# Folding the second half's norm into a made weight product, and moving the FFN weight clamp to GpSimd

## The chip, the cores and the metric

One Trainium2 chip, 8 cores, one program on all of them: core b computes sequence b of a batch of 8, with the same weights. Nothing is exchanged between cores. The metric is the device time of the slowest core in microseconds, the median of several executions. Engines are named TensorE (PE in the profile), VectorE (DVE), ScalarE (ACT), GpSimd (POOL) and SyncE (SP).

## The reference, cut to what matters

One decoder layer on x of shape (8, 256, 256), context of 77 rows, 16 heads of 16 dimensions:

```python
x = x + self_attention(layernorm(x), Wq, Wk, Wv, Wo)        # hyperbolic distances
x = x + cross_attention(layernorm(x), ctx, Wq, bq, Wk, bk, Wv, bv, Wo, bo)
x = x + ffn(layernorm(x), w1, conv_w, conv_b, w2)

# in cross_attention
q = (queries @ Wq + bq)                  # queries = layernorm(x), no scale and shift
A = softmax(scale * q k^T)               # scale = 1/sqrt(16), bq is not zero here

# in the ffn: both weights are rounded to three values
scale = 1.0 / clip(mean(abs(w)), 1e-05)
wq    = clip(round(w * scale), -1, 1) / scale
```

All data are fp32 in and out.

## The kernel before, in words

A core's 256 tokens are two halves of 128 (tt = 0 and 1), each with its tokens on the 128 partitions. Features are two blocks of 128 (k). The program is one hand-written list of instructions for each engine (the blocks from line 997 on); each engine works its list in order, and `wait_ge` on semaphores ties them together. An instruction that waits holds back everything behind it on its engine.

Self-attention is done in eight groups (query half x four heads). Groups 0 to 3 belong to half 0, 4 to 7 to half 1. ScalarE makes the weights of a group (`act_weights`), `pe_pv` multiplies them with V. Then, for each half: `pe_ob` transposes the outputs (OT), `dve_z` normalises them (Z), `pe_zT` and `dve_zT` make Z's transpose ZT, and `pe_y` adds ZT x Wo to x, which `pe_residual` put into the bank before. `y_bank(tt)` then holds the new x of that half, still in PSUM.

Cross-attention starts from it, for each half: `dve_moments` (L228, L234, L236) gives mean and variance, `pool_rstd` (L246) the reciprocal root on GpSimd, `dve_normalise` (L251) XN, `pe_exT` and `dve_exT` (L644) its transpose EXNT, `pe_qx` (L420) the product with XWq, `dve_qx` (L649) adds the bias and gives QX. `pe_sx` (L433) makes the scores of four heads (b = 0 to 3), each block in bank b of pA; `dve_max` (L654) and `dve_less_max` (L659) subtract the row maximum, `act_px` (L903) takes the exponential, `pe_pT` (L440) transposes it into the same bank b of pA, `act_pT` (L911) or `dve_pT` (L671) copies it out, and `pe_xo` (L453) multiplies with the values. Since scores of half 1 lie in the banks of half 0's transposes, `pe_sx(1, b)` waits for the copy of block b of half 0.

TensorE's list around the change, from L1234: ob(0), residual, zT(0), y(0), residual(1), warm-up matmuls, pv(4), exT(0), pv(5), qx(0), pv(6), pv(7), sx(0, all), ob(1), zT(1), y(1), pT(0,0), pT(0,1), exT(1), pT(0,2), qx(1), pT(0,3), sx(1, all), xo(0, all), warm-up, pT(1, all), xo(1, all). `pe_warm` is matmuls whose result nobody reads.

The FFN weights lie in Wst, 2048 columns a partition for each of two. `pool_wround` (L831, GpSimd) scales them and adds a large constant so that they are rounded, `dve_wcut` (L837, VectorE, four instructions of 1024 columns) clamps them, `pool_wput` (L843, GpSimd) takes the constant away and converts. GpSimd's list there: reciprocal root of half 0, wround twice, `pool_taps` (L986, three instructions), reciprocal root of half 1, wait for the clamps, wput twice, the two roots of the FFN norm. `pool_abs` (L809, L811, L814) belongs to the mean of the weights, early in the program.

A matmul on fp32 shows as two instructions (passes) in the profile, a transpose as one.

Of the kernel before, what the change touches and what calls it, by code (L numbers as in the profile page):

```python
# [63 lines left out]
def layer(nc, x, ctxT, wqk, wv, wo, xwq, xbqk, xwkv, xbv, xwo, xbo, w1, cw, cb, w2, ident_d, parity_d, out):  # L64
    with ExitStack() as stack:
# [17 lines left out]
        Wv, Wo = sb("Wv", [P, DK, D]), sb("Wo", [P, DK, D])  # L83
# [39 lines left out]
        EXNT = sb("EXNT", [P, TT, DK, P])  # L123
# [3 lines left out]
        def late(first, n, form="p c -> p c", **sizes):  # L127
# [50 lines left out]
        c_set, e_set, id_made = sem("c_set"), sem("e_set"), sem("id_made")  # L178
# [18 lines left out]
            sem(s) for s in ("x1b_made", "exT_full", "exT_read", "qx_full", "qx_read", "sx_full", "mx_made", "sx_read", "px_made"))  # L197
        pT_full, xo_full, ox_put, xb_full, rx_made, zx_made, zxT_full, yx_full, x2_made = (
# [128 lines left out]
        def pe_group(pe, m):  # L327

            qh, c = divmod(m, NG)
            if qh == 0:  # L330
                for chunk in (("QK", c), ("INV", c // 2)):
                    chunk_read(pe, CHUNKS.index(chunk))
# [59 lines left out]
        def pe_kv(pe):  # L392

            pe.wait_ge(ctx_in, 16 * 5)
# [17 lines left out]
        def pe_exT(pe, tt):  # L412
            pe.wait_ge(norms["E"]["xn"], tt + 1)
            pe_transposes(pe, pB[2 + tt][:, 0:D], XN, tt).then_inc(exT_full, 1)

        def pe_qx(pe, tt):
            pe.wait_ge(exT_read, tt + 1)
            for o in range(DK):
                for k in range(DK):
                    last = pe.matmul(pB[2 + tt][:, D + o * P:D + (o + 1) * P], XWq[:, k, o * P:(o + 1) * P], EXNT[:, tt, k, :], start=(k == 0), stop=(k == DK - 1))  # L420
            last.then_inc(qx_full, 1)

        def pe_sx(pe, tt, b):
# [5 lines left out]
            else:  # L429
                pe.wait_ge(pT_read[b % 2], b // 2 + 1)  # L430
            rows = slice(ROW * b, ROW * (b + 1))
            for o in range(DK):
                last = pe.matmul(pA[:, b, o * 2 * NS:(o + 1) * 2 * NS], QX[rows, tt, o, :],  # L433
                                 KX[rows, o].rearrange("p e s -> p (e s)"), start=True, stop=True)
            last.then_inc(sx_full, 1)

        def pe_pT(pe, tt, b):
            pe.wait_ge(px_made, NG * tt + b + 1)
            for j in range(G):
                last = pe.transpose(pA[0:NS, b, j * P:(j + 1) * P], PX[:, tt, G * b + j, :], ident[:, :])  # L440
# [169 lines left out]
        def dve_kv(v):  # L610

            v.wait_ge(kv_full, 1)
            for o in range(DK):
# [720 lines left out]
```

## Time and profile before

| | |
|---|---|
| median of 3 executions | 101.76 us (101.46 to 105.37) |
| the profiled execution | 101.63 us |
| its span, slowest core (core 4) | 99.7 us |
| spans of the eight cores | 98.0 to 99.7 us |
| busy, of the span: PE, DVE, ACT, POOL | 77%, 74%, 62%, 36% |

The span runs from the first to the last instruction of a core. A view "in order of time" gives start, duration, engine, line, operation, what is written and read, how many instructions were merged into the row and, in brackets, how long the engine sat idle before it and for whom it waited. The chain in order of time is the sequence of work that ended last, each piece released by the one before it.

### The profile page before, as it was taken

The page shows a single profiled execution, that of the slowest core. Times are in us where ns is not written, and L with a number is a line of the kernel's source. Part 1 is how long each engine was busy: PE and PEld are TensorE (multiplying, and loading weights), DVE is VectorE, ACT ScalarE, POOL GpSimd, SP SyncE. Part 2 cuts the span into 40 slices and gives each one's busy share as a digit, 9 for nine tenths or more (in the row PEclk, how much of TensorE's full clock was granted, in tenths as well). Part 3 has the DMA queues.
Part 4 walks back from the last instruction along what each step waited for, and adds up shares of the span by engine and source line. Part 5 has one row for each costly group of instructions (what it writes and reads, how often), then busy time and mean ns, then how long its engine had stood idle before and what let it go on. Part 6 is the DMA issues. An engine that isn't in the chain of part 4 may idle for free.

```text
span 99.7 us, 1907 instructions; the slowest of 8 cores (98.0 to 99.7 us)
## 1 busy us (share of the span) xinstructions
PE 76.7 (77%) x752; PEld 56.2 (56%) x752; DVE 73.9 (74%) x165; ACT 61.9 (62%) x84; POOL 36.0 (36%) x36
## 2 busy tenths in 40 slices
PE   0089989949688449995879678999798679997680
PEld 0043467839577349872538456776476258883450
DVE  0430586995999999999969589889854839996751
ACT  5030596689689999999998235437706771951440
POOL 7151004999999800000069932000940400000220
PEclk9999999985555555599999985999999999999999
DMA  1969998960000000000000000000000000000003
GB/s 33 224 167 283 373 298 251 254 56 7 0 0 7 0 0 3 7 0 0 0 3 7 0 0 0 0 0 7 0 0 0 0 0 0 0 0 7 0 0 105
DMA packets 4752, 5.21 MB, mean 52 GB/s; under 512 B 1083, under 2 KB 3976, under 8 KB 4744
## 3 DMA queue, kind: packets, MB, share of 16 engines
q1 hardware_dynamic: 4456, 4.90, 19.3%
q10 hardware_dynamic: 288, 0.20, 0.6%
q8 instruction: 6, 0.10, 0.4%
q14 instruction: 2, 0.02, 0.1%
HBM read 4.83 MB, written 0.26 MB: 51 GB/s over the span
## 4 chain that ended last, share of the span: by engine, by line
PE 27%; issue 19%; POOL 18%; DMA 13%; DVE 13%; ACT 5%; SPq 2%; DVEq 1%; POOLq 0%
DMA Wst<-in_w 13%; POOL U L978 9%; PE pB L524 5%; POOL S L809 4%; DVE MX L654 3%; POOL S L814 2%; POOL S L811 2%; PE pB L420 2%; PE pB L257 2%; PE pA L476 2%; PE pB L548 2%; PE pA L509 2%; PE pA L440 2%; PE pB L365 2%; PE pA L433 2%
## 5 line engine op out<-in xcount | busy, mean ns | idle before, releaser
L345 PE MATMUL pA<-QKT 20*128 20x128 f32 x80 | 5.7, 424 | 5.2 <-DVE U L601 3.9
L978 POOL TENSOR_TENSOR U<-S,R 128x1024 f32<-128x1024 f32 x4 | 9.3, 2368 | 0.0
L345 PEld LDWEIGHTS pA<-QKT 20*128 20x128 f32 x80 | 4.3, 291 | 6.5 <-DVE U L601 4.8
L898 ACT ACTIVATE U<-S 128x2048 f32<-128x2048 f32 (+1 forms) x5 | 7.7, 1567 | 0.3
L246 POOL TENSOR_TENSOR Ers<-Eve,minus_half 128x1 f32<-128x1 f32 x2 | 1.1, 554 | 18.8 <-DVE Eve L236 18.8
L894 ACT ACTIVATE S<-U 128x2048 f32<-128x2048 f32 x4 | 7.6, 1903 | 0.2
L257 PE MATMUL pB<-ident,XN 128*128 128x128 f32 x8 | 2.5, 408 | 6.4 <-DVE XN L703 5.3
L843 POOL TENSOR_SCALAR W<-Wst 128x2048 bf16<-128x2048 f32 x2 | 3.8, 1897 | 8.4 <-DVE Wst L837 8.4
L776 POOL TENSOR_TENSOR S<-S,E 128x512 f32<-128x512 f32 x1 | 1.3, 1267 | 15.1 <-ACT E L951 15.1
L809 POOL TENSOR_SCALAR S<-Wst 128x1024 f32<-128x1024 f32 x1 | 3.6, 3634 | 8.4 <-DMA Wst<-in_w 8.4
L903 ACT ACTIVATE R<-R 128x308 f32<-128x308 f32 x8 | 3.5, 456 | 4.9 <-DVE R L659 4.9
L275 PE MATMUL pB<-Wqk,XNT 128*128 128x512 f32 x8 | 6.2, 934 | 0.0
L365 PE MATMUL pB<-U,V 128*32 128x128 f32 x128 | 5.8, 337 | 0.0
L591 DVE TENSOR_SCALAR U<-pA 128x1024 f32<-128x1024 f32 x4 | 4.9, 1217 | 1.2 <-PE pA L345 1.2
L440 PE MATMUL pA<-ident,R 128*77 128x128 f32 x32 | 5.5, 316 | 0.2
L911 ACT ACTIVATE PXT<-pA 77x512 f32<-77x512 f32 x6 | 3.5, 589 | 3.4 <-PE pA L440 3.4
L524 PE MATMUL pB<-U,S 128*128 128x256 f32 x24 | 5.5, 379 | 0.0
L556 DVE TENSOR_REDUCE NRM<-R 128x32 f32<-128x512 f32 x2 | 1.4, 686 | 5.4 <-ACT R L853 5.4
L440 PEld LDWEIGHTS pA<-ident,R 128*77 128x77 f32 x32 | 4.4, 174 | 1.5 <-ACT R L903 1.3
L257 PEld LDWEIGHTS pB<-ident,XN 128*128 128x128 f32 x8 | 1.1, 187 | 7.4 <-issue 5.0
L884 ACT ACTIVATE S<-U 128x1024 f32<-128x1024 f32 x4 | 4.2, 1053 | 1.4 <-DVE U L601 1.3
L365 PEld LDWEIGHTS pB<-U,V 128*32 128x32 f32 x128 | 4.6, 133 | 0.9 <-ACT U L898 0.4
(179 smaller groups left out, 224.1 us busy)
## 6 DMA issues: line engine op xcount, KB each, us to landing
Wst<-in_w SPq DMA_DIRECT2D x2, 1024.0 KB, 11.9
Wqk<-in_wqk SPq DMA_DIRECT2D x2, 256.0 KB, 5.0
XWkv<-in_xwkv SPq DMA_DIRECT2D x1, 512.0 KB
X<-in_x SPq DMA_DIRECT2D x1, 256.0 KB, 3.1
Wv<-in_wv SPq DMA_DIRECT2D x1, 256.0 KB, 7.1
Wo<-in_wo SPq DMA_DIRECT2D x1, 256.0 KB, 6.0
XWq<-in_xwq SPq DMA_DIRECT2D x1, 256.0 KB, 5.6
XWo<-in_xwo SPq DMA_DIRECT2D x1, 256.0 KB, 6.3
```

The lines of the kernel that those rows point to most:

```text
L257: last = pe.transpose(bank[:, k * P:(k + 1) * P], src[:, tt, k * P:(k + 1) * P], ident[:, :])
L275: last = pe.matmul(pB[2 + tt][:, :], XNT[:, k, tt * P:(tt + 1) * P], Wqk[:, k, :], start=(k == 0), stop=(k == DK - 1))
L345: last = pe.matmul(banks[:, i, o:o + P], left[rows, kt * P:(kt + 1) * P], QKT[rows, c, 1, qh * P:(qh + 1) * P], start=True, stop=True)
L365: last = pe.matmul(pB[0][ROW * i:ROW * (i + 1), g * P:(g + 1) * P], V[:, kt, G * g + i, :], w[:, i, kt, :], start=(kt == 0), stop=(kt == T ...
L440: last = pe.transpose(pA[0:NS, b, j * P:(j + 1) * P], PX[:, tt, G * b + j, :], ident[:, :])
L524: last = pe.matmul(conv_bank(c), TAP[:, k, 2 * CONV_PAIRS.index(i) + c % 2, :], HC[:, c, k:k + T], start=(k == 0), stop=(k == TAPS - 1))
L591: v.tensor_scalar(group_of(U, m), inverses(m), RMAX, -2.0, ALU.min, ALU.mult).then_inc(rm_made, 1)
L809: g.tensor_scalar(half, part, 0.0, -2.0, ALU.min, ALU.mult).then_inc(abs_step, 1)
L884: a.activation(S[:, m, :], U[:, m, :], ACT.Sqrt)
L894: a.activation(S[:, m:m + n, :], U[:, m:m + n, :], ACT.Ln, bias=bias, scale=scale).then_inc(ln_made, n)
L898: a.activation(U[:, m:m + n, :], S[:, m:m + n, :], ACT.Exp, scale=-1.0 if m in ONE_ROOT else -2.0).then_inc(w_made, n)
L978: e.tensor_tensor(U[:, m, :], a[:, m, :], b[:, m, :], ALU.add).then_inc(made, 1)
```

## The change

For half 1 alone, the norm of the cross-attention is no longer applied to the tokens.

- XWq is centred in place: the sum of its rows (a product with ones, `pe_xq_sum`) divided by 256 is subtracted (`dve_centre_xq`). A product with it takes the token's mean away by itself.
- WoXq = Wo x XWq is made on the chip: `pe_woT` transposes Wo, `act_woT` copies it, `pe_wx` multiplies in two pieces, which lie in one bank, and `act_wx` copies each before the next is made.
- The query of half 1 is then XWq x (the input's transpose, XNT, made at the start) + WoXq x ZT, four products for each of two blocks (`pe_qx_sums`), plus the bias times the standard deviation (`pe_qx_bias`, with BQ, the bias row made at the start, and STD, the identity scaled by the deviation). It is the query times the deviation; `act_px` divides by it in the exponential's scale (`escale`).
- GpSimd makes deviation, reciprocal root and escale in `pool_std`, in place of `pool_rstd` for half 1.
- The first score block of half 1 has bank pB[0] for itself; the others and the transposes move one bank down. TensorE's list now has sx(1, b) in turn with pT(0, b + 1).
- Clamping the FFN weights goes from VectorE to GpSimd, two instructions of 2048 columns, the first ahead of `pool_std`, the second behind it.
- The small transfer bqk goes from SyncE's queue to ScalarE's.

```diff
+        def pe_woT(pe):
+            for k in range(DK):
+                for j in range(DK):
+                    o = (k * DK + j) * P
+                    last = pe.transpose(pA[:, 2, o:o + P], Wo[:, j, k * P:(k + 1) * P], ident[:, :])
+            last.then_inc(wot_full, 1)
+        def pe_xq_sum(pe):
+            pe.wait_ge(c_set, 3)
+            for k in range(DK):
+                last = pe.matmul(pA[:, 3, 0:D], ones[:, :], XWq[:, k, :], start=(k == 0), stop=(k == DK - 1))
+            last.then_inc(xq_sum, 1)
+        def pe_wx(pe, i):
+            if i == 0:
+                pe.wait_ge(wot_read, 1)
+                pe.wait_ge(xq_centred, DK)
+                pe.wait_ge(qx_read, DK)
+            else:
+                pe.wait_ge(wx_read, 1)
+            for k in range(DK):
+                last = pe.matmul(pB[2][:, i * D:(i + 1) * D], WoT[:, k, i * P:(i + 1) * P], XWq[:, k, :], start=(k == 0), stop=(k == DK - 1))
+            last.then_inc(wx_full, 1)
+        def pe_qx_sums(pe):
+            pe.wait_ge(zT_read, TT)
+            pe.wait_ge(wx_read, DK)
+            for o in range(DK):
+                cols = slice(o * P, (o + 1) * P)
+                for k in range(DK):
+                    pe.matmul(qx_bank(1, o), XWq[:, k, cols], XNT[:, k, P:2 * P], start=(k == 0), stop=False)
+                for k in range(DK):
+                    pe.matmul(qx_bank(1, o), WoXq[:, k, cols], ZT[:, 1, k, :], start=False, stop=False)
+        def pe_qx_bias(pe):
+            pe.wait_ge(std_put, 1)
+            for o in range(DK):
+                last = pe.matmul(qx_bank(1, o), BQ[:, o * P:(o + 1) * P], STD[:, :], start=False, stop=True)
+            last.then_inc(qx_full, 1)
+        def sx_bank(tt, b):
+            if tt == 1 and b == 0:
+                return pB[0]
+            return pA[:, b - tt, :]
...
+                if b == 2:
+                    pe.wait_ge(wot_read, 1)
+                if b == 3:
+                    pe.wait_ge(xq_centred, DK)
+            elif b:
+                pe.wait_ge(pT_read[(b - 1) % 2], (b - 1) // 2 + 1)
...
+        def dve_centre_xq(v):
+            v.wait_ge(xq_sum, 1)
+            for k in range(DK):
+                v.scalar_tensor_tensor(out=XWq[:, k, :], in0=pA[:, 3, 0:D], scalar=-1.0 / D, in1=XWq[:, k, :], op0=ALU.mult, op1=ALU.add).then_inc(xq_centred, 1)
+        def dve_std(v):
+            v.wait_ge(std_made, 1)
+            v.tensor_scalar(STD[:, :], ident[:, :], estd[:, :], None, ALU.mult).then_inc(std_put, 1)
...
-        def dve_wcut(v, i, n):
-            v.wait_ge(w_scaled[i], 1)
-            half = Wst[:, i, n * FH:(n + 1) * FH]
-            v.tensor_scalar(half, half, ROUND - 1.0, ROUND + 1.0, ALU.max, ALU.min).then_inc(w_cut[i], 1)
+        def pool_wcut(g, i):
+            g.wait_ge(w_scaled[i], 1)
+            g.tensor_scalar(Wst[:, i, :], Wst[:, i, :], ROUND - 1.0, ROUND + 1.0, ALU.max, ALU.min).then_inc(w_cut[i], 1)
...
+        def pool_std(g):
+            n = norms["E"]
+            g.wait_ge(half_set, 1)
+            g.wait_ge(n["vareps"], TT)
+            g.tensor_tensor(estd[:, :], n["ve"][:, 1:2], half[:, :], ALU.pow).then_inc(std_made, 1)
+            g.tensor_tensor(n["rs"][:, 1:2], n["ve"][:, 1:2], minus_half[:, 1:2], ALU.pow).then_inc(n["rstd"], 1)
+            g.wait_ge(n["rstd"], TT)
+            g.tensor_scalar(escale[:, :], n["rs"][:, 1:2], HD ** -0.5, None, ALU.mult).then_inc(escale_made, 1)
...
GpSimd's list
             pool_taps(g)
-            pool_rstd(g, "E", (1,))
-            g.wait_ge(w_cut[1], 2)
+            pool_wcut(g, 0)
+            pool_std(g)
+            pool_wcut(g, 1)
...
ScalarE's list
+            act_woT(a)
             act_ot(a, 1)
-            for bs in ((0, 1), (2, 3)):
-                for b in bs:
-                    act_px(a, 0, b)
-                for b in bs:
-                    act_pT(a, 0, b)
-            for b in range(NG):
+            act_wx(a, 0)
+            act_px(a, 0, 0)
+            act_wx(a, 1)
+            act_px(a, 0, 1)
+            act_px(a, 0, 2)
+            act_pT(a, 0, 0)
+            act_px(a, 0, 3)
+            act_pT(a, 0, 1)
+            act_pT(a, 0, 2)
+            act_px(a, 1, 0)
+            act_pT(a, 0, 3)
+            for b in range(1, NG):
                 act_px(a, 1, b)
...
VectorE's list
             dve_qx(v)
+            dve_centre_xq(v)
             dve_max(v, 0, 0)
...
             dve_moments(v, "E", (1,))
+            dve_max(v, 0, 3)
+            dve_std(v)
+            dve_less_max(v, 0, 3)
             dve_x1b(v, 1)
-            dve_max(v, 0, 3)
-            dve_normalise(v, "E", 1)
-            dve_less_max(v, 0, 3)
-            dve_exT(v, 1)
-            for n in range(2):
-                dve_wcut(v, 0, n)
-            dve_qx(v, 1)
-            dve_wcut(v, 1, 0)
+            dve_qx_folded(v)
             dve_softmax(v, 1)
-            dve_wcut(v, 1, 1)
...
TensorE's list
             pe_residual(pe, y_bank(1), X, 1)
-            pe_warm(pe, 2, pA[:, 3, :], ident_b)
+            pe_woT(pe)
             pe_pv(pe, NG)
-            pe_exT(pe, 0)
+            pe_xq_sum(pe)
+            pe_exT(pe)
...
             pe_ob(pe, 1)
+            pe_wx(pe, 0)
             pe_zT(pe, 1)
+            pe_wx(pe, 1)
             pe_y(pe, 1)
-            for b in (0, 1):
-                pe_pT(pe, 0, b)
-            pe_exT(pe, 1)
+            pe_pT(pe, 0, 0)
+            pe_qx_sums(pe)
+            pe_qx_bias(pe)
+            pe_sx(pe, 1, 0)
+            pe_pT(pe, 0, 1)
+            pe_sx(pe, 1, 1)
             pe_pT(pe, 0, 2)
-            pe_qx(pe, 1)
+            pe_sx(pe, 1, 2)
             pe_pT(pe, 0, 3)
-            for b in range(NG):
-                pe_sx(pe, 1, b)
+            pe_sx(pe, 1, 3)
```

## Rows read from the trace of the kernel before

**Rows 1.** The page's first part: busy us, share of the span, instructions

```profile
PE 76.7 (77%) x752; PEld 56.2 (56%) x752; DVE 73.9 (74%) x165; ACT 61.9 (62%) x84; POOL 36.0 (36%) x36
```

**Rows 2.** The chain in order of time, core 4: start us, us, what

```profile
58.42 1.40 PE pB L388 x4
...
63.21 1.12 PE pB L420 x8
64.33 0.02 issue
64.35 0.62 DVE QX L649 x2
...
66.70 0.39 DVE R L659
...
69.18 1.10 PE pA L440 x8
70.28 1.34 PE pB L453 x32
```

**Rows 3.** All of GpSimd in order of time: start us, us, engine, line

```profile
16.39 3.63 POOL L809 TENSOR_SCALAR S<-Wst 128x1024 f32<-128x1024 f32 x1 [8.42 <-DMA Wst<-in_w]
20.11 2.36 POOL L811 TENSOR_TENSOR S<-S,Wst 128x1024 f32<-128x1024 f32 x1
...
51.36 3.93 POOL L831 TENSOR_SCALAR Wst<-Wst,wrec 128x2048 f32<-128x2048 f32 x2
55.25 3.05 POOL L986 TENSOR_TENSOR S<-ident,CW 128x512 f32<-128x512 f32 x3
60.77 0.55 POOL L246 TENSOR_TENSOR Ers<-Eve,minus_half 128x1 f32<-128x1 f32 x1 [2.46 <-DVE Eve L236]
69.71 3.76 POOL L843 TENSOR_SCALAR W<-Wst 128x2048 bf16<-128x2048 f32 x2 [8.40 <-DVE Wst L837]
77.59 0.55 POOL L246 TENSOR_TENSOR Frs<-Fve,minus_half 128x1 f32<-128x1 f32 x1 [4.12 <-DVE Fve L236]
```

**Rows 4.** Instructions in order of time, several stretches of core 4

```profile
8.20 0.50 PEld L275 LDWEIGHTS pB<-Wqk,XNT 128*128 128x128 f32 x2 [1.46 <-DMA Wqk<-in_wqk]
...
48.72 1.13 PE L388 MATMUL pA<-Wo,ZT 128*128 128x256 f32 x4 [0.38 <-DVE ZT L640]
...
52.00 0.44 PE L257 MATMUL pB<-ident,XN 128*128 128x128 f32 x2 [0.69 <-DVE XN L251]
...
55.25 0.60 ACT L907 ACTIVATE OT<-pB 128x512 f32<-128x512 f32 x1 [0.83 <-PE pB L365]
...
55.91 0.66 PE L373 MATMUL pB<-ident,OT 128*128 128x128 f32 x4
55.92 0.86 DVE L654 TENSOR_REDUCE MX<-pA 128x4 f32<-128x308 f32 x2 [1.12 <-PE pA L433]
...
59.60 1.91 PE L440 MATMUL pA<-ident,R 128*77 128x128 f32 x8
...
60.60 0.41 DVE L636 TENSOR_TENSOR X1B<-pB,bo 128x256 f32<-128x256 f32 x1
...
65.02 1.27 PE L433 MATMUL pA<-KX,QX 32*128 32x154 f32 x16 [0.27 <-DVE QX L649]
...
66.21 1.10 PE L453 MATMUL pB<-PXT,VX 77*32 77x128 f32 x32
...
67.25 0.60 PE L264 MATMUL pB<-ident_b 128*128 128x512 bf16 x2
```

**Rows 5.** Stretch 58 to 62 us, cores 4 and 0; PEclk stands after POOL

```profile
core 4: us, PE busy (x) PEld busy (x) DVE busy (x) ACT busy (x) POOL busy (x), PEclk, DMA share, GB/s
58.00:62.00 4.00, 3.14 (x13) 2.52 (x13) 3.70 (x11) 1.79 (x4) 0.85 (x2) 0.65 0.00 0
...
58.00:62.00 4.00, 2.66 (x21) 2.12 (x20) 3.78 (x11) 2.49 (x6) 0.55 (x1) 1.00 0.00 0
```

**Rows 6.** Groups by form, 50 to 72 us: busy us, mean ns of one

```profile
L837 DVE TENSOR_SCALAR Wst<-Wst 128x1024 f32<-128x1024 f32 x4 | 2.7, 684 | 0.0
```

**Rows 7.** Line L809 on cores 6 and 1: min/median/max ns, starts

```profile
L809 POOL TENSOR_SCALAR S<-Wst x1: 3637/3637/3637, 15.7 to 15.7; 128x1024 f32<-128x1024 f32 x1
...
L809 POOL TENSOR_SCALAR S<-Wst x1: 3634/3634/3634, 17.2 to 17.2; 128x1024 f32<-128x1024 f32 x1
```

More of the change, by code:

```diff
@@ L82, in layer @@
         Wqk = sb("Wqk", [P, DK, 2 * D])
-        Wv, Wo = sb("Wv", [P, DK, D]), sb("Wo", [P, DK, D])
+        Wv, Wo, WoT = (sb(s, [P, DK, D]) for s in ("Wv", "Wo", "WoT"))
+        WoXq = sb("WoXq", [P, DK, D])
+        BQ = sb("BQ", [P, D])
+        half = sb("half", [P, 1])
         XWq, XWo = sb("XWq", [P, DK, D]), sb("XWo", [P, DK, D])
@@ L122, in layer @@
         X1B = sb("X1B", [P, TT, D])
-        EXNT = sb("EXNT", [P, TT, DK, P])
+        EXNT = sb("EXNT", [P, DK, P])
+        estd, escale = sb("estd", [P, 1]), sb("escale", [P, 1])
+        STD = sb("STD", [P, P])
         QX = sb("QX", [P, TT, DK, P])
@@ L329, in pe_group @@
             qh, c = divmod(m, NG)
+            if m == 0:
+                pe.wait_ge(bq_read, 1)
             if qh == 0:
@@ L410, in pe_wtot, with pe_bq @@
             last.then_inc(w_tot, 1)
[L412 to L417, printed above, removed]
+        def pe_bq(pe):
+            pe.wait_ge(bq_in, 16)
+            for o in range(DK):
+                last = pe.matmul(pA[:, 1, o * P:(o + 1) * P], bqk[:, 0, o:o + 1].broadcast_to([P, P]), ident[:, :], start=True, stop=True)
+            last.then_inc(bq_full, 1)
@@ L418, in pe_qx, with qx_bank @@
+        def qx_bank(tt, o):
+            if tt == 0:
+                return pB[2][:, D + o * P:D + (o + 1) * P]
+            return pB[3 - o][:, D:D + P]
+        def pe_qx(pe):
+            pe.wait_ge(exT_read, 1)
             for o in range(DK):
                 for k in range(DK):
-                    last = pe.matmul(pB[2 + tt][:, D + o * P:D + (o + 1) * P], XWq[:, k, o * P:(o + 1) * P], EXNT[:, tt, k, :], start=(k == 0), stop=(k == DK - 1))
+                    last = pe.matmul(qx_bank(0, o), XWq[:, k, o * P:(o + 1) * P], EXNT[:, k, :], start=(k == 0), stop=(k == DK - 1))
@@ L423, in pe_sx @@
+        def pe_qx_bias(pe):
+            pe.wait_ge(std_put, 1)
+            for o in range(DK):
+                last = pe.matmul(qx_bank(1, o), BQ[:, o * P:(o + 1) * P], STD[:, :], start=False, stop=True)
[4 more added lines that the diff above has]
+            return pA[:, b - tt, :]
         def pe_sx(pe, tt, b):
@@ L439, in pe_pT @@
             for j in range(G):
-                last = pe.transpose(pA[0:NS, b, j * P:(j + 1) * P], PX[:, tt, G * b + j, :], ident[:, :])
+                last = pe.transpose(pT_bank(tt, b)[:, j * P:(j + 1) * P], PX[:, tt, G * b + j, :], ident[:, :])
             last.then_inc(pT_full, 1)
@@ L1032, in _ @@
             g.memset(plus_round[:, :], ROUND).then_inc(c_set, 1)
+            g.memset(half[:, :], 0.5).then_inc(half_set, 1)
             g.wait_ge(id_in, 16)
```

68 lines of the change are left out of this document (46 added, 22 removed).

## The prediction

> **What bounds the kernel now.** The page's first part [rows 1] comes first: no engine is busy for more than 77% of the span, so the end is set by a chain through several engines, and totals decide nothing. The chain in order of time [rows 2] is read next, in the stretch the change rewrites. In the second half of the tokens (tt=1) the attention output projection y(1) runs on TensorE from 58.42 to 59.82; then follow statistics, the reciprocal root on GpSimd, normalise, transposes and the query product (63.21 to 64.33), the query copy QX (ready at 64.97), scores, softmax, the last eight transposes of exponentials (69.18 to 70.28) and the value products. From y(1)'s end to QX is 5.15 us. It is this piece the change wants to shorten. Third, the list of all GpSimd instructions [rows 3]: it is idle from 58.3 to 60.8 and from 61.3 to 69.7, so it seems to have room. Last, single instructions between 48 and 70 us, for durations and for who is late [rows 4].
>
> The profiled execution took 101.63 us with a span of 99.7 (1.9 us lie around it); the median is 101.76. The sum is made against 101.63, and the 0.13 between them is under what I can forecast.
>
> **Head of the program.** The bias row needs four TensorE passes and a ScalarE copy before the first projections. TensorE waits there for a weight transfer, 1.46 us of idle weight load at 8.20 [rows 4], and four passes of 128 columns take about 0.6 us (eight took 1.12 [rows 2]). Moving the small bias transfer to ScalarE's queue delays only a table load that is not needed until 5.8. Cost nothing; without the cover 0.6 us.
>
> **Weight product, first piece.** The four transposes of Wo stand where two warm-up matmuls stood, and cost as much: four transposes took 0.66 [rows 4]. The column sum of XWq is four passes of 256 columns, like y(0), which took 1.13 with its drain, so about 1.0 back to back. Ahead of the transposes at 52.00 TensorE was idle for 0.69 [rows 4], so 0.3 to 0.4 sticks out and pushes everything behind it, since TensorE then runs without a gap to 56.6. Centring XWq on VectorE, two passes of 256 columns at about 0.42, lies in its 1.12 us wait ahead of the first maximum [rows 4]; the last first-half score block, which now waits for it, loses at most 0.1. The copy of the transposed Wo (512 columns, 0.60 like OT) fits ScalarE's 0.83 idle before OT [rows 4].
>
> **Weight product, second piece.** wx(0) starts behind the transposes of OT, which end at 56.57 + 0.35 = 56.9, and takes 1.0, to 57.95; the transposes of Z that stood at 57.47 wait for it. wx(1) waits for ScalarE's copy of wx(0), because both lie in one bank: about 0.4 for 256 columns (512 took 0.60), so wx(1) runs 58.45 to 59.45. y(1) is queued behind it and starts at 59.45 instead of 58.42. It ends at about 60.6, if TensorE holds the full clock: core 4 stood at 0.65 in 58 to 62 us where core 0 had 1.00 [rows 5], and y(1) took 1.40 there against 1.13 for the same four passes at 48.72.
>
> **The new query.** Behind y(1): four transposes pT(0,0) 0.55 (eight took 1.10 [rows 2]), then the sums, eight products or 16 passes, twice the old query's eight passes of 1.12, so 2.3, to 63.45; the bias product, four passes, 0.6, to 64.05; two copies as before, 0.62, to 64.7. Nothing of the old chain of pow, normalise, transposes and EXNT is left on this path, yet QX comes only 0.27 earlier: the removed latency is paid in TensorE work.
>
> **Scores in turn with transposes.** Formerly the four score blocks stood together and ended at 65.02 + 1.27 = 66.29, all first-half transposes being done. Now pT(0,1) to (0,3) stand between them in TensorE's order although their inputs lie ready earlier: from QX, 1.15 for the blocks (1.0 to 1.27) and 3 x 0.55, to 67.5. Behind them TensorE still has 1.10 of value products, 0.60 of warm-up and 16 transposes, 2.2 at 0.55 per four: 3.9 us [rows 4]. Old end of the transposes: 70.28. New: 71.45. So this part alone gives +1.2, bounded by +0.3 (the block latency hides in VectorE's softmax) and +1.9.
>
> **The clamp.** VectorE loses four clamps of 0.68 [rows 6]. One of them ran from 63 us and three between waits, so little of that is on the path. GpSimd gets two clamps of 128x2048, the first ahead of the root that gives std. GpSimd's list [rows 3]: rounding ends at 55.3, the three tap products at 58.3. No clamp of GpSimd is in the trace. Nearest rows: multiply and add on 2048 columns, 1.97 us, 0.96 ns a column; min and multiply on 1024 columns, 3.63 us, 3.55 ns a column. Both are one-input instructions on fp32; what differs is min. It cannot well be a first-call cost or contention: its duration is 3634 to 3637 ns on all eight cores, starting anywhere from 15.7 to 17.2 [rows 7], while transfers and VectorE work stood differently around it. Scaled by columns a clamp takes 7.2 us. Low end 1.97 (like multiply-add). High end: if each min or max adds 2.6 ns a column, 6.15 ns, 12.6 us. I take 7.2, since the row nearest in kind has a comparison in it.
>
> In Perfetto Trace Analysis, section GPSIMD Engine Instruction, the Trainium skill says to time such instructions by start-to-start spacing rather than by their span; here min-multiply to the next start is 16.39 to 20.11, 3.72 us, and the two multiply-adds span 3.93 together, so the gap in price stands by that reading too.
>
> With 7.2 the clamp runs 58.3 to 65.5; the root (0.56 [rows 3]) to 66.1; STD on VectorE to 66.35. Queued behind STD on VectorE are the subtraction of the fourth maximum and X1B, 0.39 [rows 2] and 0.41 [rows 4], 0.8 together, to 67.15, and on TensorE behind the waiting bias product everything: second-half scores, the first half's remaining transposes, its value products. Bias 66.4 to 67.0; QX 67.15 to 67.77, which is 3.05 later than without the stall. **Sum:** +1.2 + 3.05 = +4.2 (rounded), 101.63 + 4.2 = **105.8 us**. The stall starts to cost when std is later than the sums' end at 63.45, that is from a clamp of 4.3 us on; below, it is hidden.
>
> The second clamp runs from 66.9 to 74.1 and the two conversions, 3.8 us, to 77.9; the last norm, which waited until 77.59, now asks at 81.8, so they stay hidden. If TensorE's clock falls in the 3 us hole at 63.5 to 66.4, transposes take nearly double (core 4's lower stretch shows the level, 0.65 mean [rows 5]): up to +1.5.
>
> **Rivals.** (a) The clamp is as fast as multiply-add, 2 us: it ends at 60.3, ahead of std's input. Only TensorE's +1.2 stays: 102.8. For it: four multiply-add instructions at 0.92 to 0.96 ns a column [rows 3]. Against: the min row.
> The Trainium skill (GPSIMD Engine Reference, section Engine selection) names elementwise add, mul and max in one row and calls one-input operations roughly line-rate, which speaks for this rival and against my price; the min row here does not agree.
> (b) Each comparison costs: 12.6 us. The clamp ends at 70.9, std 5.4 later than forecast, giving 111.2; the second clamp and conversions then end at 88.6, past the last norm's need at 87.1, giving about 112.7.
> (c) Other side: the fold does what it is shaped for. Clamp hidden, weight products slip into TensorE's holes so y(1) is not late, and the score/transposes order hides behind softmax. QX comes 1.1 earlier than now (64.7 less about 0.85 that wx(1) cost) and TensorE's low clock in 58 to 62 goes, worth up to 0.3 on y(1) and 0.6 on the eight transposes behind it, which took 1.91 there and 1.10 later [rows 2, 4]: 99.6. It decides only if the clamp is under 4.3 us and the tail is not TensorE's; the 3.9 us of queued work speaks against it.
>
> **Numbers.** Forecast 0.57, its own range 104.7 to 107.3; rival (a) 0.22; (b) or a price between 0.12; (c) 0.04; a clamp priced between 4.3 and 6 us 0.05 (103 to 104.6). The range 102.2 to 107.6 leaves out (b), (c) and the lower edge of (a). Faster, same and slower are cut at 2% (99.7 and 103.8), about what this measurement can tell: 0.04, 0.23, 0.73 (of the 0.05, one part in five stays within 2%).
>
> **What would show it.** On GpSimd, the clamp's duration (7.2 against 2 or 12.6) and std's root starting near 65.5; on TensorE, the bias product waiting for STD some 3 us, wx(1) starting right behind ScalarE's copy and y(1) near 59.5; last score block about 1.2 us later relative to QX than before. I am wrong if the clamp is short, if y(1) is not late, or if QX to last transposes takes less than the old 5.3 us.

## The result and the profile after

| | before | after |
|---|---|---|
| median | 101.73 us (101.40 to 105.37) | 116.73 us (115.52 to 117.33) |
| profiled execution | 101.63 us | 116.38 us |
| spans of the eight cores | 98.0 to 99.7 us | 110.5 to 114.2 us |

The change makes the kernel slower: the ratio is 1.146 (95% interval 1.138 to 1.155), +15 us where +4.2 was forecast and 107.6 was the upper end. In most executions of after, and in many below, two or more cores of a die never get above a granted clock of 0.81 in the stretches read here; "undisturbed" means a core or an execution without that, all rows below are from undisturbed cores unless said, and the ratios leave such executions out as far as they could (of the two behind the ratio of after one still has two such cores, of the two of experiment 4 both have).

The page's first part of after, which answers to [rows 1]. The page is of the slowest core, core 4, which is a disturbed one (clock 0.743):

```profile
PE 93.0 (81%) x780; PEld 71.4 (63%) x780; DVE 72.0 (63%) x162; ACT 63.8 (56%) x88; POOL 51.0 (45%) x41
```

TensorE is 16 us busier with 28 instructions more; in the undisturbed core 2 it is busy for 86.9 us, 13 more than the same core in before (73.6). Twenty-eight passes at 0.11 to 0.26 (from sums of 128 and y of 256 columns) are 3 to 7 us; the rest is the same work at a lower clock.

After, core 2 (span 111.7), instructions in order of time: start us, us, engine, line, what, and in brackets idle time and releaser. It answers to [rows 2 to 4]:

```profile
58.16 7.08 POOL L934 TENSOR_SCALAR Wst<-Wst 128x2048 f32<-128x2048 f32 x1
59.54 1.03 PE L397 MATMUL pB<-Wo,ZT 128*128 128x256 f32 x4
...
65.31 0.56 POOL L1099 TENSOR_TENSOR estd<-Eve,half 128x1 f32<-128x1 f32 x1
65.91 0.29 DVE L741 TENSOR_SCALAR STD<-ident,estd 128x128 f32<-128x128 f32 x1 [4.08 <-POOL estd L1099]
66.25 0.71 PE L486 MATMUL pB<-STD,BQ 128*128 128x128 f32 x4 [3.46 <-DVE STD L741]
66.81 7.09 POOL L934 TENSOR_SCALAR Wst<-Wst 128x2048 f32<-128x2048 f32 x1
67.00 0.49 DVE L747 COPY QX<-pB 128x128 f32<-128x128 f32 x2
67.54 0.83 PE L509 MATMUL pB<-KX,QX 32*128 32x154 f32 x4 [0.58 <-DVE QX L747]
68.30 1.14 PE L520 MATMUL pA<-ident,R 128*77 128x128 f32 x4
...
75.46 1.95 PE L533 MATMUL pB<-PXT,VX 77*32 77x128 f32 x32
...
78.17 3.62 PE L520 MATMUL pA<-ident,R 128*77 128x128 f32 x16
```

y(1) is L397, the clamp L934, the score blocks L509, the transposes of exponentials L520. Up to QX everything is within 0.3 us of where the prediction put it. Behind QX it is not: a turn (score block plus four transposes) takes 2.4 us (three of them fill 68.30 to 75.46), and the last transposes end at 81.79, 14.3 us behind QX (67.49), where before took 5.3.

Stretches of the same core, PEclk behind POOL; it answers to [rows 5]:

```profile
60.00:64.00 4.00, 2.79 (x23) 2.50 (x21) 1.38 (x5) 1.41 (x4) 4.00 (x1) 1.00 0.00 0
64.00:66.00 2.00, 0.00 (x0) 0.00 (x0) 0.09 (x1) 0.00 (x0) 1.92 (x3) 1.00 0.00 0
66.00:68.00 2.00, 1.17 (x7) 0.98 (x8) 1.41 (x5) 0.46 (x1) 1.83 (x3) 1.00 0.00 0
68.00:72.00 4.00, 4.00 (x16) 2.87 (x15) 1.34 (x3) 0.73 (x2) 4.00 (x1) 0.52 0.00 0
...
76.00:80.00 4.00, 4.00 (x39) 3.13 (x32) 1.51 (x4) 0.99 (x2) 1.75 (x1) 0.50 0.00 0
80.00:84.00 4.00, 3.30 (x43) 2.73 (x42) 1.81 (x6) 2.29 (x6) 0.00 (x0) 0.77 0.00 0
```

The clock is full up to 68, behind a stretch in which TensorE did nothing, and stands at 0.50 (1.2 instead of 2.4 GHz) for some 13 us just where TensorE has most to do. In the other undisturbed cores it falls sooner, between 64 and 68, and stays at 0.50 about as long.

### The profile page after: what moved, and what is told of

It reads as the page before. It is cut to its first block, busy times and chain, and to the rows that moved or that the text cites. A ratio compares the mean times of both kernels' runs of the same rounds, so it can differ in the third digit from the quotient of the medians.

```text
span 114.2 us, 1977 instructions; the slowest of 8 cores (110.5 to 114.2 us)
## 1 busy us (share of the span) xinstructions
PE 93.0 (81%) x780; PEld 71.4 (63%) x780; DVE 72.0 (63%) x162; ACT 63.8 (56%) x88; POOL 51.0 (45%) x41
## 4 chain that ended last, share of the span: by engine, by line
PE 33%; POOL 26%; issue 19%; DMA 11%; DVE 4%; ACT 2%; SPq 2%; DVEq 1%; POOLq 0%
DMA Wst<-in_w 11%; POOL U L1092 8%; PE pB L604 6%; PE pA L520 5%; POOL Wst L934 4%; PE pA L509 3%; POOL Wst L929 3%; POOL S L907 3%; PE pB L533 3%; POOL S L1110 3%; POOL S L912 2%; POOL S L909 2%; PE pA L556 2%; PE pA L614 2%; PE pA L589 2%
## 5 line engine op out<-in xcount | busy, mean ns | idle before, releaser
L934 POOL TENSOR_SCALAR Wst<-Wst 128x2048 f32<-128x2048 f32 x2 | 14.2, 7087 | 0.2
L520 PE MATMUL pA<-ident,R 128*77 128x128 f32 x32 | 7.1, 385 | 0.0
L752 DVE TENSOR_REDUCE MX<-pA 128x4 f32<-128x308 f32 x7 | 3.2, 475 | 5.7 <-PE pA L509 5.7
L520 PEld LDWEIGHTS pA<-ident,R 128*77 128x77 f32 x32 | 5.9, 221 | 1.5 <-issue 0.8
L604 PE MATMUL pB<-U,S 128*128 128x256 f32 x24 | 6.7, 437 | 0.0
L253 POOL TENSOR_TENSOR Frs<-Fve,minus_half 128x1 f32<-128x1 f32 x2 | 1.1, 558 | 12.3 <-DVE Fve L243 12.3
L374 PE MATMUL pB<-U,V 128*32 128x128 f32 x128 | 6.5, 363 | 0.0
L604 PEld LDWEIGHTS pB<-U,S 128*128 128x128 f32 x24 | 5.2, 222 | 0.8
L271 PE MATMUL pA<-ident_b 128*128 128x512 bf16 x17 | 5.7, 457 | 0.0
L509 PE MATMUL pA<-KX,QX 32*128 32x154 f32 x28 | 5.4, 416 | 0.0
```

Source lines behind the costliest of these rows:

```text
L271: pe.matmul(bank, src[:, :], src[:, :].unsqueeze(1).broadcast_to([P, 4, P]), start=True, stop=True)
L374: last = pe.matmul(pB[0][ROW * i:ROW * (i + 1), g * P:(g + 1) * P], V[:, kt, G * g + i, :], w[:, i, kt, :], start=(kt == 0), stop=(kt == T ...
L509: last = pe.matmul(sx_bank(tt, b)[:, o * 2 * NS:(o + 1) * 2 * NS], QX[rows, tt, o, :], KX[rows, o].rearrange("p e s -> p (e s)"), start=Tr ...
L520: last = pe.transpose(pT_bank(tt, b)[:, j * P:(j + 1) * P], PX[:, tt, G * b + j, :], ident[:, :])
L604: last = pe.matmul(conv_bank(c), TAP[:, k, 2 * CONV_PAIRS.index(i) + c % 2, :], HC[:, c, k:k + T], start=(k == 0), stop=(k == TAPS - 1))
L934: g.tensor_scalar(Wst[:, i, :], Wst[:, i, :], ROUND - 1.0, ROUND + 1.0, ALU.max, ALU.min).then_inc(w_cut[i], 1)
```

## The experiments

Three questions: is it the clamp's stall, the order of scores and transposes, or something else (the second clamp beside the softmax, whose time it covers, 66.8 to 73.9) that makes QX to transposes so long? Why does the clock fall? Does the fold itself gain? Edits are to after unless another base is named. Each ratio is to executions of before that were made beside the experiment.

**1. Fold alone.** Clamps back on VectorE, one each ahead of QX, behind it, inside the softmax (behind its block 1) and behind it.

```diff
GpSimd's list
-            pool_wcut(g, 0)
             pool_std(g)
-            pool_wcut(g, 1)
VectorE's list
             dve_x1b(v, 1)
+            dve_wcut(v, 0, 0)
             dve_qx_folded(v)
+            dve_wcut(v, 0, 1)
             dve_softmax(v, 1)
+            dve_wcut(v, 1, 1)
...
```

> The changed kernel with the clamps back on VectorE, four of 1024 columns, two of them in VectorE's waits behind QX and behind the second maximum. Everything else of the change stays. Forecast of the first step for this part alone: +1.2, so 102.5 to 103.3. Rival (c) of the forecast: the fold gains about 1 us, 100 to 101. Contention or turn-taking as the cause of the long stretch: 108 or more.

Median 112.8 us of four; the one undisturbed execution took 109.43. So neither price of the fold is met, and the long stretch has another cause than the clamp. In the profiled execution cores 0 and 4 took 100.9 and 101.8, cores 1 and 5 took 106.1 and 105.9. Core 0 in order of time:

```profile
63.48 0.79 PE L509 MATMUL pB<-KX,QX 32*128 32x154 f32 x4 [0.99 <-DVE QX L747]
64.20 0.66 PE L520 MATMUL pA<-ident,R 128*77 128x128 f32 x4
64.80 0.79 PE L509 MATMUL pA<-KX,QX 32*128 32x154 f32 x4
...
68.13 1.10 PE L533 MATMUL pB<-PXT,VX 77*32 77x128 f32 x32
...
69.61 1.91 PE L520 MATMUL pA<-ident,R 128*77 128x128 f32 x16
```

and core 1:

```profile
65.98 0.70 PE L520 MATMUL pA<-ident,R 128*77 128x128 f32 x4
66.61 1.39 PE L509 MATMUL pA<-KX,QX 32*128 32x154 f32 x4
...
73.02 3.62 PE L520 MATMUL pA<-ident,R 128*77 128x128 f32 x16
```

At full clock a turn takes 1.31 us: 0.72 from one block's start to the transposes, 0.59 for these. In before four adjacent blocks took 1.27 together [rows 4]. So QX (63.43) to the last transposes (71.52) is 8.1 us. In core 1 the clock falls behind the second turn, and the same rows take nearly twice as long. The clamp is off GpSimd here, the wait for STD is gone, and of TensorE's waits ahead of the turns only the one for QX is left (0.99 us). The fall still comes, in some cores.

**2. Clamp alone.** Before, with `pool_wcut(g, 0)` ahead of `pool_rstd(g, "E", (1,))`, `pool_wcut(g, 1)` behind it and VectorE's clamps dropped.

> The kernel before with only the clamps moved to GpSimd, the first ahead of the reciprocal root of half 1, the second behind it. The root comes at 66.0 instead of 60.8, 4.8 us later for everything behind it, while TensorE runs out of work after two blocks of transposes. Stall alone: about 101.7 + 4.8 less 1 of clamps that VectorE no longer does, 105 to 106.5. Clock theory: TensorE is idle some 5 us, falls to half clock, and loses several us more in the work behind, 110 to 115, with a granted clock near 0.5 for some 10 us from 67 on.

110.58 us (110.19 to 111.01), ratio 1.088 (1.070 to 1.106), cores of the profiled execution 103.8 to 108.4. Core 4, stretches as above:

```profile
60.00:64.00 4.00, 0.00 (x0) 0.00 (x0) 0.00 (x0) 0.00 (x0) 3.92 (x2) 0.69 0.00 0
64.00:68.00 4.00, 2.81 (x13) 2.77 (x14) 1.35 (x3) 1.05 (x2) 3.91 (x2) 0.50 0.00 0
```

With the old norm the root holds up every engine but GpSimd, and the clock falls too. In core 4 most of the loss is the stall: from y(1) to QX it takes 12.3 us, where undisturbed cores of before at full clock took 6.0, and behind QX 5.3 us as in before, since the clock is back. In cores 2, 6 and 7 the clock is still at 0.50 behind QX, and that piece takes 8.6 us.

**3. Clamp behind the deviation.** GpSimd's order is std, clamp 0, conversion 0, clamp 1, the two FFN roots, conversion 1.

> The changed kernel with GpSimd's list reordered: standard deviation first, then clamp 0, conversion 0, clamp 1, the two roots of the FFN norm, conversion 1. The clamps stay on GpSimd at 7.1 us each. Clock and stall theory: the bias product is no longer held back, QX comes near 64.7, no hole, clock stays up; time 102.3 to 103.3 (the +1.2 of the weight product and the score order, and up to 0.4 for the root of the FFN norm, for which GpSimd comes free at about 78). Contention theory: clamp 0 still runs beside the scores, so the stretch behind QX stays long, 109 or more.

Median 114.79 us of four, the best 111.73. The undisturbed cores of the profiled execution form two groups again, 100.8 and 101.3 (clock 0.882), and 105.7 and 105.9 (0.871), as in experiment 1: the stall is gone, and the fall in the turns is not. So the clamps cost nothing behind the deviation, as long as VectorE has no clamps beside them (experiments 10 and 11).

**4. The wait filled.** Sixteen bf16 matmuls of `pe_warm` stand between `pe_qx_sums` and `pe_qx_bias`.

> The changed kernel with 16 warm-up matmuls of 128x512 bf16 (about 0.21 us each at full clock, 3.4 us) between the query sums and the bias product, so TensorE works through the 3.5 us in which it waited for STD. Clock theory: the clock fell only because of that hole, so the granted clock from 66 to 80 us stays near 1.00, the stretch from QX to the last second-half transposes takes about 6.7 us instead of 14.3, and the time is 104.5 to 106.5, the 105.8 of the forecast. Rival, contention: the second clamp on GpSimd (66.8 to 73.9) and the turn-taking of scores and transposes make that stretch long; then warm-up changes nothing and the time stays at 115 to 117.

115.78 us (114.19 to 117.46), ratio 1.125 (1.104 to 1.146). Core 2, stretches as above:

```profile
66.00:68.00 2.00, 1.02 (x6) 0.83 (x7) 1.49 (x5) 0.46 (x1) 1.83 (x4) 1.00 0.00 0
68.00:70.00 2.00, 2.00 (x13) 1.45 (x12) 0.59 (x2) 0.59 (x1) 2.00 (x1) 0.90 0.00 0
70.00:72.00 2.00, 2.00 (x8) 1.55 (x7) 0.75 (x2) 1.03 (x2) 2.00 (x1) 0.50 0.00 0
```

The hole is gone (TensorE is busy from 62 to 66), but half of the next stretch is still idle (0.40 us for STD, 0.58 for QX), and the fall comes 2 us later. In the six undisturbed cores QX to the last transposes takes 9.7 to 12.8 us, less than in after and more than the 8.1 at full clock. The hole alone is not the cause.

**5. Both waits filled.** As 4, and four more of them between bias product and first score block, where TensorE waits for QX.

> The changed kernel with 16 warm-up matmuls in the wait for STD and 4 more (0.85 us) in the 1 us wait for the query copy. If the clock falls because of waits alone, it now stays up and undisturbed cores come to 103 to 105 us of span. If the turn-taking stretch itself is too thin for the clock, it still falls, at 70 to 72 us, as with the 16 alone, and the cores stay at 106 to 110.

The undisturbed execution took 109.8 us, cores 103.3 to 107.6 with clocks 0.889 to 0.919 (after's core 2: 0.847). Core 2:

```profile
64.95 7.09 POOL L934 TENSOR_SCALAR Wst<-Wst 128x2048 f32<-128x2048 f32 x1
65.13 0.49 DVE L747 COPY QX<-pB 128x128 f32<-128x128 f32 x2
65.89 0.79 PE L509 MATMUL pB<-KX,QX 32*128 32x154 f32 x4
66.61 0.66 PE L520 MATMUL pA<-ident,R 128*77 128x128 f32 x4
...
72.02 1.91 PE L520 MATMUL pA<-ident,R 128*77 128x128 f32 x16
```

QX to the last transposes is 65.62 to 73.93, 8.3 us instead of 14.3, with the same turns and with the second clamp beside most of it, and so it is in all eight cores, whose clock stays at 1.00 there. This settles two things: the six us are the clock's, and the second clamp slows next to nothing there. It is one execution; in the other three, single cores beside the disturbed ones take 108.9 to 109.9 at 0.859 to 0.876, and no trace shows why.

**6. Turns alone.** Before, with the banks of the change and this order, norm, query and clamps as they were.

```diff
-            for b in (0, 1):
-                pe_pT(pe, 0, b)
+            pe_pT(pe, 0, 0)
             pe_exT(pe, 1)
-            pe_pT(pe, 0, 2)
             pe_qx(pe, 1)
-            pe_pT(pe, 0, 3)
-            for b in range(NG):
-                pe_sx(pe, 1, b)
+            pe_sx(pe, 1, 0)
+            pe_pT(pe, 0, 1)
...
```

> The kernel before with the score blocks of half 1 in turn with the transposes of half 0, and the banks this needs; norm, query and clamps as before. Turn-taking theory: QX to the last transposes 7.5 to 8.5 us at full clock against 5.3, and most cores fall to half clock in it, 4 to 5 us more: 107 to 111, with cores that keep the clock some 5 us shorter than those that do not. Rival (order harmless, as the first forecast priced it, +1.4): 102.5 to 103.5 and no fall beyond the one at 58 to 62.

111.36 us (111.12 to 116.08), ratio 1.093 (1.085 to 1.101), cores 107.0 to 109.3. Core 0:

```profile
60.00:64.00 4.00, 2.34 (x14) 1.74 (x14) 3.60 (x8) 0.46 (x1) 0.00 (x0) 0.97 0.00 0
64.00:68.00 4.00, 4.00 (x14) 2.94 (x14) 1.34 (x3) 0.90 (x2) 0.00 (x0) 0.50 0.00 0
```

This part alone costs 9 us, with no clamp on GpSimd and no new products. Taking the first half's transposes out of the waits of the old norm leaves TensorE idle there (1.7 of the 4 us in 60 to 64), and the fall follows in all eight cores, with 14.4 to 14.9 us from QX to the last transposes; this run does not tell the idle time from the turns.

**7. Scores together.** Experiment 1 with the fold's other half undone:

```diff
             pe_qx_sums(pe)
+            pe_pT(pe, 0, 1)
+            pe_pT(pe, 0, 2)
             pe_qx_bias(pe)
-            pe_sx(pe, 1, 0)
-            pe_pT(pe, 0, 1)
...
+            pe_pT(pe, 0, 3)
+            for b in range(NG):
+                pe_sx(pe, 1, b)
```

> The fold with the clamps on VectorE, and TensorE's order set back in one point: the first half's transposes (0,1) and (0,2) ahead of the bias product, (0,3) behind it, and the four second-half score blocks together. Turn-taking theory: a score block alone takes 0.72 us (it took 0.32 when four ran together, on different row groups), and the thin stretch lets the clock fall. Then QX to the last second-half transposes falls from 8.1 us (full clock, fold_alone) to about 5.3, the clock stays at 1.00 on most cores between 64 and 75, and the time is 101.5 to 104. Rival, the weight product's own work lowers the clock wherever it is followed by a wait: most cores still fall near 67 and the time stays at 108 or more.

103.79 us (102.86 to 108.29), ratio 1.017 (1.007 to 1.026); cores 99.0 to 101.8 with clocks 0.883 to 0.914, as before's. From 112.8 (109.43 in the undisturbed execution) by nothing but TensorE's order, and ScalarE's that goes with it. QX to the last transposes is 6.4 us, not the 5.3 expected. The new order does two things at once: it undoes the turns, and its transposes fill TensorE's waits for STD and QX.

**8. Order only.** After with this order, clamps left on GpSimd.

> The changed kernel with its clamps on GpSimd ahead of STD left as they are, and only the second-half scores put back together behind the transposes. This is the missing corner: clamp late and scores together. Both-causes theory: the stall of about 3 us stays; if the wait alone can bring the clock down, it falls near 68 but has less TensorE work left to slow: 107 to 111. If the clock falls only where waits and turn-taking meet, it stays at 1.00: 103.8 (scores_together) + 3.0 = 106 to 107.5. If turn-taking made nearly all of the loss, 104 to 105.

109.66 us (108.89 to 109.84), ratio 1.075 (1.070 to 1.081). Core 2:

```profile
64.00:68.00 4.00, 0.93 (x6) 0.52 (x4) 1.07 (x4) 0.45 (x2) 3.75 (x5) 1.00 0.00 0
68.00:72.00 4.00, 3.94 (x52) 3.33 (x52) 2.34 (x7) 2.01 (x5) 4.00 (x1) 0.58 0.02 4
...
76.00:80.00 4.00, 3.29 (x46) 2.60 (x44) 2.65 (x10) 1.72 (x5) 2.68 (x2) 1.00 0.00 0
```

The wait for STD lets the clock fall by itself, but it is back by 76, and less is queued in the slow stretch. It costs 5.9 us over experiment 7: y(1) to QX takes 8.3 us in core 2 and up to 8.8 in others, against 5.1 there, and QX to the last transposes 6.2 to 8.0 against 6.4.

**9. No comparison.** The first clamp is a multiply by one and an add of zero, the second a maximum alone. This kernel leaves out the clamping of the FFN weights.

> The changed kernel with other arithmetic in place of the two clamps on GpSimd, so the FFN weights are not clamped (part of the computation left out): the first instruction multiplies by 1 and adds 0, the second is a max alone, each 128x2048. If a comparison is what makes GpSimd slow: 2.0 us for the first, about 7 for the second. If any pair of operations other than a real multiply-add is slow: 2.0 and 2.0. STD is then not late; the stretch behind QX stays long by the turn-taking theory, 8 us or, with the clock fallen, 13.

107.97 us, one execution. GpSimd, core 2:

```profile
57.81 1.90 POOL L935 TENSOR_SCALAR Wst<-Wst 128x2048 f32<-128x2048 f32 x1
...
62.49 5.37 POOL L937 TENSOR_SCALAR Wst<-Wst 128x2048 f32<-128x2048 f32 x1
```

That is rival (a) made real as far as the clamp ahead of STD goes. Its cores 2 to 5 and 7, which keep the clock, take 100.7 to 101.9, with the 2 us around the span near the 102.8 that the rival gave; cores 0, 1 and 6 fall in the turns and take 104.8 to 105.8.

**10 and 11. One clamp on GpSimd, behind the root.** Once with the fold (scores together, first clamp on VectorE behind QX), once in before.

```diff
GpSimd's list of before
             pool_rstd(g, "E", (1,))
-            g.wait_ge(w_cut[1], 2)
+            pool_wcut(g, 1)
VectorE's list: dve_wcut(v, 1, 0) and dve_wcut(v, 1, 1) dropped
```

> The fold, made as good as the runs suggest: scores together, the three left transposes behind the bias product (in the wait for the query copy), the first clamp in two halves on VectorE in its wait for the first score block, the second on GpSimd behind STD (7.1 us, ahead of both conversions, done by about 73). No clamp is left inside the second-half softmax, which held the stretch behind QX up by 0.7 in scores_together. Theory: 0.3 from the earlier query and 0.7 to 1.0 from the softmax, so 101.3 to 102.6, no gain over the kernel before beyond 0.5%, since the weight product's TensorE work (some 3 us more) takes what the shorter chain gives. Rival: the shorter chain shows at last, under 100.5.

> The kernel before with one thing of the change: the second weight's clamp on GpSimd, behind the reciprocal root of half 1, where it has 16 us of room. VectorE loses two clamps of 0.68, one in the wait ahead of the first maximum, one just ahead of the copies of the second half's transposes. Theory: GpSimd's 7.1 us are hidden there, and at most 0.5 is gained: 101.2 to 101.9. Rival: a slow clamp on GpSimd costs wherever it stands, 103 or more.

With the fold 109.16 us, ratio 1.071 (1.067 to 1.076); in before 109.27 us, ratio 1.074 (1.069 to 1.079). Both missed what was expected for one reason, at different places. Core 0 of the second:

```profile
59.92 7.08 POOL L836 TENSOR_SCALAR Wst<-Wst 128x2048 f32<-128x2048 f32 x1
61.28 6.86 DVE L842 TENSOR_SCALAR Wst<-Wst 128x1024 f32<-128x1024 f32 x2
68.06 0.60 DVE L649 TENSOR_SCALAR QX<-pB,bqk 128x128 f32<-128x128 f32 x2
68.71 1.72 PE L433 MATMUL pA<-KX,QX 32*128 32x154 f32 x16 [5.70 <-DVE QX L649]
```

Two VectorE clamps, 0.68 each in [rows 6], take 6.86 us: the first does not get through until GpSimd's instruction ends at 67.0. QX waits behind them. With the fold the two stand behind QX, which is on time. Core 0:

```profile
64.88 7.65 DVE L940 TENSOR_SCALAR Wst<-Wst 128x1024 f32<-128x1024 f32 x2
...
74.32 3.05 PE L520 MATMUL pA<-ident,R 128*77 128x128 f32 x13 [5.86 <-ACT R L1023]
```

Here the softmax of half 1 waits behind them, TensorE is idle for 5.9 us, and QX to the last transposes takes 12.9 us. In both kernels the clock then falls to 0.50 (between 66 and 76) on every core, with no turns in TensorE's list: a long wait is enough for the fall.

The Trainium skill (SBUF — State Buffer, section Who interferes with whom) says that VectorE in a two-port mode, which tensor_scalar can enter, and GpSimd exclude each other for a whole instruction; the trace agrees, with 6.26 us for the first of the two clamps and 0.67 for the second.

**12. The clean fold.** Scores together with the three transposes behind the bias product, all clamps on VectorE where it has time (two behind QX, two later), GpSimd as in 3 without clamps.

> The fold with scores together, the three left transposes behind the bias product, all four clamps on VectorE and none beside a long GpSimd instruction or inside the second-half softmax: the first weight's two ahead of the first maximum, the second weight's two in VectorE's waits of the FFN part (behind the transposed output, and ahead of the first hidden block). Port theory from the run before (VectorE's fp32 clamp from SBUF to SBUF cannot run while a GpSimd instruction is under way): the two clamps take 0.7 each again. Then the query comes about 0.5 earlier than in the kernel before, and its stretch to the last transposes takes 5.3 us: 101.0 to 102.4, within 1% of the kernel before. Rival: the clock falls here too, 105 or more.

107.7 us (106.78 to 108.38) beside 105.77 for before; all executions of it and ten of the eleven of before were disturbed, so no ratio is given. The six undisturbed cores of the profiled execution took 98.5 to 100.8, where before's eight took 98.0 to 99.7. Core 1 of it:

```profile
58.77 1.03 PE L397 MATMUL pB<-Wo,ZT 128*128 128x256 f32 x4
...
62.51 0.49 DVE L747 COPY QX<-pB 128x128 f32<-128x128 f32 x2
...
66.42 2.64 PE L520 MATMUL pA<-ident,R 128*77 128x128 f32 x16
```

and core 2 of before, at full clock:

```profile
57.40 1.13 PE L388 MATMUL pB<-Wo,ZT 128*128 128x256 f32 x4 [0.52 <-DVE ZT L640]
...
62.82 0.61 DVE L649 TENSOR_SCALAR QX<-pB,bqk 128x128 f32<-128x128 f32 x2
...
68.73 1.32 PE L453 MATMUL pB<-PXT,VX 77*32 77x128 f32 x32
```

From y(1)'s start to QX the fold takes 4.2 us instead of 6.0, so it does shorten that piece by 1.8. But y(1) starts 1.4 later in this pair: 0.75 of it between y(0) and y(1), where the weight products stand (10.70 us against 9.95 in this core of before and 9.70 in most others), the rest ahead of y(0). And QX to the last transposes (69.1; 68.7 before) is 6.1 instead of 5.3, as the three transposes behind the bias product keep TensorE until 63.7, when QX has been ready since 63.0. The gain is paid back: the best that the fold reached is about parity, as far as these disturbed executions let one say.

**Taken together** (medians, us; in brackets undisturbed executions, single ones but for 103.6, the median of three):

| | no clamp ahead of STD, clamps on VectorE | clamp ahead of STD, on GpSimd |
|---|---|---|
| scores together | 103.8 (103.6) | 109.7 |
| scores in turns | 112.8 (109.4) | 116.7 (115.5) |
| in turns, waits filled | not run | (109.8) |

By the undisturbed executions the two parts add up: the turns cost 5.8 us in either column, and the clamp 6.1 in either row, each with its share of low clock. With the 1.9 that is left with scores together and no clamp on GpSimd, that is the 14 us by which the undisturbed execution of after (115.5) lies above before.

## Why the prediction was wrong

The step that failed is the one beside the sum: low clock was priced at up to 1.5 us, and it took about 6 from TensorE's work behind QX. Two smaller ones failed with it: the score blocks in turns were priced too low, and the head of the program was put at nothing.

The sum was made against core 4 of before, which is its slowest core and a late one: its clock had fallen in 58 to 62 [rows 5], so that y(1) to QX took 6.54 us there and 6.03 in the cores at full clock. Against it, the last transposes of core 2 of after end 11.5 us later (81.79 against 70.28): 2.5 stand ahead of QX, 2.8 are the turns at full clock (8.1 against 5.3, experiment 1) and 6.2 the half clock (14.3 against 8.1). The sum had +2.8, +1.4 and nothing. Like against like (undisturbed cores, and of before those at full clock in the last two rows):

| piece, us | before | after | measured | forecast |
|---|---|---|---|---|
| start of y(0), median | 47.5 | 48.3 | +0.8 | nothing |
| y(0) to y(1) | 9.70 | 10.70 | +1.0 | +1.0 |
| y(1) to QX | 6.03 | 8.84 | +2.8 | +1.8 |
| QX to last transposes | 5.3 | 13.5 to 14.9 | +8.2 to +9.6 | +1.4 |

(Core 2 of before has 9.95 in the second row; core 2 of after has 11.10 in the second and 7.95 in the third.) The rest of the program takes 29.4 to 30.0 us in both.

- **The clock: the step that broke the forecast.** It stood beside the sum as "up to +1.5", priced as if only transposes in and just behind the hole were slow. Measured, the clock is at 0.50 from 68 to about 81 and takes 6 us from that core. What the runs show of its cause: with turns but no wait ahead of them it stays (experiment 5, all eight cores); a long wait with no turns behind it brings it down (experiments 8, 10 and 11); a wait of about 1 us with turns behind it brings it down in some cores (experiments 1, 3 and 9); experiment 7, with neither, keeps it, and there even a wait of 1.11 us behind the scores (core 0) does it no harm. Filling the wait for STD alone is not enough (experiment 4). So in these runs the waits ahead lower it, and the turns add to the work that then runs slow; that turns with no wait ahead do not lower it rests on one execution. Why cores of one execution differ (experiment 1) is open; so is what in the turns the clock answers to, since TensorE shows as 4.00 busy of 4 us there.
- **Scores in turn with transposes: mechanism right, size off.** The failed term is "1.15 for the blocks". A block of four passes was priced as a quarter of four adjacent blocks, 0.3 us. Each block reads its own 32 partitions, and adjacent ones run over one another, 1.27 us for the four; alone, with transposes between, a block takes 0.72. Four blocks and three transposes are 63.48 to 68.13, 4.65 us instead of 2.8. The part as a whole, with the 0.27 by which the query was to come earlier, was bounded by +1.9; 2.8 less 0.27 is 2.5, above it.
- **Head of the program: put at nothing, and it costs.** The bias row's passes were to be covered by the wait for a weight transfer. Core 3, two rows of before and three of after:

```profile
6.55 5.61 PE L275 MATMUL pB<-Wqk,XNT 128*128 128x512 f32 x8
10.21 0.69 ACT L853 ACTIVATE R<-pB,Brs 128x512 f32<-128x512 f32 x1 [3.03 <-PE pB L275]
...
6.43 1.06 PE L425 MATMUL pA<-ident,bqk 128*128 128x128 f32 x4
7.28 4.98 PE L282 MATMUL pB<-Wqk,XNT 128*128 128x512 f32 x8
10.58 0.69 ACT L965 ACTIVATE R<-pB,Brs 128x512 f32<-128x512 f32 x1 [2.67 <-PE pB L282]
```

  The passes (L425) hold TensorE for 0.85 us ahead of the first projections. From the first statistics to ScalarE's first read of these projections it takes 6.0 to 6.4 us in the cores of before, and 5.8 to 7.7 (median 6.8) in the undisturbed ones of after. No run takes the bias row out of the fold, so that it is the whole 0.8 is not shown; experiments 6 and 11, which have no bias row, take 5.3 to 6.6.
- **First and second piece: right** (y(0) to y(1), +1.0). That y(1) starts at 59.54, where 59.45 was forecast, is luck in part: the head's 0.8 was left out, and core 4 of before was late by itself. The **new query** was priced too high: the sums run from 60.10 to 61.89 in core 0 of experiment 1, 1.8 us and not 2.3. It is hidden here by the wait for STD.
- **The clamp: right.** Priced at 7.2 from the row with a minimum, measured 7.08; rival (b) falls. The Trainium skill (GPSIMD Engine Reference, section Engine selection), weighed in the prediction, calls one-input work roughly line-rate; that fits multiply and add (1.90) and not a maximum (5.37). The start (58.16 in core 2, 58.40 in core 4) and the end (65.2 and 65.5) are as forecast.
- **The stall: right in its mechanism and its end, too small in size.** STD at 65.91 (66.1 forecast), the bias product waiting 3.46 (about 3), QX ready at 67.49 (67.77). But without the stall QX comes 4.2 us behind y(1) (experiment 12), not the 5.3 of the forecast, so the clamp makes it 3.7 us later in core 2 and 4.6 in the other undisturbed cores, where 3.05 was priced. The second clamp and the conversions end at 77.7 and the last norm's roots wait for their variance until 89.08, so these stay hidden as said.
- **Rival (c), the fold gains,** is not borne out even without clamp, stall and turns (experiment 12). **Rival (a)** was right for what it named, a short clamp leaving only TensorE's part, and still missed 5 us in the cores whose clock falls.
- What the sum cannot hold is the slowest core. The median of 116.73 lies 3 us above core 2's span plus 2. Two of the three are that core 2 is a middle core: the slowest undisturbed one, core 6, takes 113.7, and in the undisturbed execution, 115.52, the slowest takes 113.4. The disturbed core 4 ends last, with 114.2 (clock 0.743).

## What to carry to other kernels

A wait of TensorE costs more than its length: ask how much TensorE work is queued right behind it and price that once at half clock; here a 3.5 us wait made the query 3.7 us later, and the low clock that began at it took 6 more from the turns and transposes behind. Work that fills waits of an engine is not free to move: the first half's transposes covered the old norm's waits, and putting them between score blocks exposed those waits and pulled apart matmuls that overlap. A few passes put ahead of the first long products are not made free by a transfer that some of the cores wait for there. Compare a core with a core of the same clock, not with the slowest. Before moving an elementwise instruction to another engine, find a row of that engine with the same operation, and look for large instructions of VectorE from SBUF to SBUF beside it.

## What was not expected of the hardware

- GpSimd's tensor_scalar on 128x2048 fp32 costs by its operations: multiply and add 1.90 us, maximum alone 5.37, maximum and minimum 7.08. The second comparison adds 1.7, the first 5.4, so the price is not per comparison.
- A VectorE clamp from SBUF to SBUF waits for the whole of a running GpSimd instruction (6.86 us for two of 0.68), while VectorE's instructions that read PSUM kept their time beside a clamp: 0.48 for a maximum at 70.80 in after, as elsewhere. So did a tensor_scalar on 128x1 from SBUF to SBUF, 0.15 at 61.29 in after and without a clamp beside it.
- Score blocks of 32 rows overlap when adjacent (1.27 us for four) and not when transposes stand between (0.72 for one).
- The granted clock fell to 0.50 in stretches in which TensorE shows no idle time at all (though 0.98 us of waiting stands ahead of them in core 1 of experiment 1), and differently on cores that run the same program in the same execution (100.9 against 106.1 us). Two disturbed cores of experiment 4 stay at 0.81 through the turns and take 9.5 us from QX to the last transposes, where five of the six at full clock before the turns fall and take 11.2 to 12.8.
